# Four buffers of normalised rows, a new order at the end of attention, and output scatters from finished tiles

## The edit

There are four buffers of normalised rows and of places instead of two. The row number travels as an int32 in the last column of a row, so the scatter reads its indices from the gathered rows; the output tile is written into the place of the tile's transposed rows (`xt_all`), and no wait for a scatter stands on VectorE any more. The orders at the end of attention and in the pure tiles are new on TensorE, VectorE, ScalarE and GpSimd. The diff, cut to its core:

```diff
-        x1 = [sb(f"x1_{b}", [P, D + 1]) for b in range(B)]
+        x1 = [sb(f"x1_{i}", [P, D + 1]) for i in range(4)]
...
         iota_e = sb("iota_e", [P, E])
-        row_no = sb("row_no", [P, NH, 1])
+        row_no = sb("row_no", [P, NH, 1], I32)
...
         place_f = sb("place_f", [P, 1])
-        place = [sb(f"place{b}", [P, 1], I32) for b in range(B)]
+        place = [sb(f"place{i}", [P, 1], I32) for i in range(4)]
...
                 if within(m - 3, NH):
-                    store_lot(m - 3, 1 - g)
+                    store_lot(m - 3)
                 if within(m - 2, NH):
                     deviation(m - 2)
                 divide(2 * m)
-            def store_lot(n, b):
+            def store_lot(n):
+                i = n % 4
                 wait_alone(pool, pool_consts, 2, (placed, n + 1))
-                nc.gpsimd.indirect_dma_start(lots, bass.IndirectOffsetOnAxis(ap=place[b][:], axis=0), x1[b][:], None,
-                                             bounds_check=LOTS - 1, oob_is_err=True).then_inc(x1_out[b], 16)
+                nc.gpsimd.indirect_dma_start(lots, bass.IndirectOffsetOnAxis(ap=place[i][:], axis=0), x1[i][:], None,
+                                             bounds_check=LOTS - 1, oob_is_err=True).then_inc(x1_out[i], 16)
...
                     pool.wait_ge(pure_planned, 13)
-                    for b in range(B):
-                        pool.wait_ge(x1_out[b], 16 * (COUNTED // 2))
+                    for i in range(4):
+                        pool.wait_ge(x1_out[i], 16 * (COUNTED // 4))
                 if t == PURE:
                     pool.wait_ge(indices_ready, 1)
-                    for b in range(B):
-                        pool.wait_ge(x1_out[b], 16 * NR)
+                    for i in range(4):
+                        pool.wait_ge(x1_out[i], 16 * (NH // 4))
                 nc.gpsimd.indirect_dma_start(rows_all[:, t, :], None, lots, bass.IndirectOffsetOnAxis(ap=idx_from[:, t:t + 1], axis=0),
                                              bounds_check=LOTS - 1, oob_is_err=True).then_inc(rows_in[t], 16)
             divide(UNITS - 5)
-            store_lot(NH - 5, 1)
+            store_lot(NH - 5)
...
             gather(3)
-            gather(4)
+            store_lot(NH - 4)
             divide(UNITS - 1)
             deviation(NH - 2)
-            store_lot(NH - 4, 0)
+            gather(4)
             deviation(NH - 1)
-            store_lot(NH - 3, 1)
-            store_lot(NH - 2, 0)
-            store_lot(NH - 1, 1)
+            store_lot(NH - 3)
+            store_lot(NH - 2)
+            store_lot(NH - 1)
...
-            def scatter(t, i):
-                wait_alone(pool, pool_consts, 2, (idx_to_ready, t + 1), (y2_ready, t + 1))
-                nc.gpsimd.indirect_dma_start(out_rows, bass.IndirectOffsetOnAxis(ap=idx_to[i][:], axis=0), y2[i][:], None,
-                                             bounds_check=B * T - 1, oob_is_err=True).then_inc(y2_out[i], 16)
-            for t in range(PURE, PURE + 4):
+            def scatter(t):
+                wait_alone(pool, pool_consts, 2, (rows_in[t], 16), (y2_ready, t + 1))
+                nc.gpsimd.indirect_dma_start(out_rows, bass.IndirectOffsetOnAxis(ap=rows_all[:, t, D:D + 1].bitcast(I32), axis=0),
+                                             xt_all[:, t, :], None, bounds_check=B * T - 1, oob_is_err=True).then_inc(y2_out, 16)
+            AHEAD = PURE + 5
+            def scattered(k):
+                return 0 if k < 2 else k - 1 if k < 7 else min(k, TILES)
+            for t in range(PURE, AHEAD):
                 gather(t)
             for k in range(TILES):
                 deviation2(k)
-                if k + PURE + 4 < TILES:
-                    gather(k + PURE + 4)
-                scatter(k, k % 2)
+                if k + AHEAD < TILES:
+                    gather(k + AHEAD)
+                for t in range(scattered(k), scattered(k + 1)):
+                    scatter(t)
...
             act.wait_ge(pure_planned, 12)
-            fetch_pure(0)
+            pure = experts_of(pure_act_words, 0)
+            fetch(0, pure[0])
+            fetch(1, pure[1])
             keep_pure(0, 2, 1)
             hidden(0)
             outs(UNITS - 2, 1, 0)
             hidden(1)
-            fetch_pure(1)
+            pure = experts_of(pure_act_words, 1)
+            fetch(2, pure[0])
+            fetch(3, pure[1])
             outs(UNITS - 1, 1, 1)
-            keep_pure(2, PURE, 2)
-            for t in range(1, PURE):
-                for j in (2 * t, 2 * t + 1):
-                    hidden(j)
-                if t + 1 < PURE:
-                    fetch_pure(t + 1)
-                else:
-                    act.wait_ge(weights_turned, 1)
-                    nc.scalar.activation(expert_weight_t[:], ps_m[:, 0:P], ACT.Copy).then_inc(weights_t_ready, 1)
-                keep_sum(t - 1)
-            keep_sum(PURE - 1)
-            keep_turned(PURE)
+            hidden(2)
+            pure = experts_of(pure_act_words, 2)
+            fetch(4, pure[0])
+            keep_pure(2, 4, 2)
+            hidden(3)
+            fetch(5, pure[1])
+            keep_pure(4, PURE, 3)
+            keep_sum(0)
+            for j in range(4, PURE_JOBS):
+                hidden(j)
+                if j + 2 < PURE_JOBS:
+                    if j % 2 == 0:
+                        pure = experts_of(pure_act_words, j // 2 + 1)
+                    fetch(j + 2, pure[j % 2])
+                if j % 2:
+                    keep_sum((j - 3) // 2)
+            act.wait_ge(weights_turned, 1)
+            nc.scalar.activation(expert_weight_t[:], ps_m[:, 0:P], ACT.Copy).then_inc(weights_t_ready, 1)
             act.wait_ge(plan_ready, 1)
             pair = experts_of(act_words, 0)
             fetch(PURE_JOBS, pair[0])
             fetch(PURE_JOBS + 1, pair[1])
+            keep_sum(PURE - 1)
+            keep_turned(PURE)
...
-            def measure(n, r, b):
+            def residual(n, r, b):
                 dve.wait_ge(pe_y, n + 1)
                 dve.wait_ge(x_res_sem[b], 16 * r + 16)
                 nc.vector.tensor_tensor(z[:], ps_m[:, 0:P], x_res[b][:], ALU.add).then_inc(z_ready, 1)
+            def moments_of_z(n):
                 dve.wait_ge(z_ready, n + 1)
                 nc.vector.bn_stats(stats[:], z[:]).then_inc(stats_ready, 1)
+            def gather_moments(n):
                 dve.wait_ge(causal_set, 1)
                 dve.wait_ge(stats_ready, n + 1)
                 nc.vector.bn_aggr(mv[:], stats[:]).then_inc(mv_ready, 1)
-                after(dve, x1_out[b], 16 * r)
-                nc.vector.tensor_copy(x1[b][:, D:D + 1], row_no[:, bass.ds(n, 1), :].rearrange("p o d -> p (o d)"))\
+            def number_rows(n):
+                after(dve, x1_out[n % 4], 16 * (n // 4))
+                nc.vector.tensor_copy(x1[n % 4][:, D:D + 1].bitcast(I32), row_no[:, bass.ds(n, 1), :].rearrange("p o d -> p (o d)"))\
                     .then_inc(x1_ready, 1)
-            def norm(n, b):
+            def measure(n, r, b):
+                residual(n, r, b)
+                moments_of_z(n)
+                gather_moments(n)
+                number_rows(n)
+            def norm(n):
                 dve.wait_ge(rstd_ready, n + 1)
-                nc.vector.tensor_scalar(x1[b][:, 0:D], z[:], mv[:, 0:1], rstd[:, 0:1], ALU.subtract, ALU.mult).then_inc(x1_ready, 1)
+                nc.vector.tensor_scalar(x1[n % 4][:, 0:D], z[:], mv[:, 0:1], rstd[:, 0:1], ALU.subtract, ALU.mult).then_inc(x1_ready, 1)
             LINKS = 7
-            def group_rows(n, b, link):
+            def group_rows(n, link):
                 v = nc.vector
                 done = STAGES * n
                 if link == 0:
                     dve.wait_ge(x1_ready, 2 * n + 2)
                     after(dve, grouped, done)
-                    v.tensor_tensor(rt_sum[:], x1[b][:, 0:1], x1[b][:, 1:2], ALU.add).then_inc(grouped, 1)
+                    v.tensor_tensor(rt_sum[:], x1[n % 4][:, 0:1], x1[n % 4][:, 1:2], ALU.add).then_inc(grouped, 1)
...
             numerator(UNITS - 1, 1, 1)
+            place_rows(NH - 3)
             measure(NH - 2, NR - 1, 0)
-            place_rows(NH - 3, 1)
-            norm(NH - 2, 0)
-            for link in range(LINKS):
-                group_rows(NH - 2, 0, link)
-            measure(NH - 1, NR - 1, 1)
-            place_rows(NH - 2, 0)
-            norm(NH - 1, 1)
-            for link in range(LINKS):
-                group_rows(NH - 1, 1, link)
-            place_rows(NH - 1, 1)
+            norm(NH - 2)
+            group_rows(NH - 2, 0)
+            group_rows(NH - 2, 1)
+            group_rows(NH - 2, 2)
+            residual(NH - 1, NR - 1, 1)
+            group_rows(NH - 2, 3)
+            moments_of_z(NH - 1)
+            group_rows(NH - 2, 4)
+            gather_moments(NH - 1)
+            group_rows(NH - 2, 5)
+            group_rows(NH - 2, 6)
+            number_rows(NH - 1)
+            norm(NH - 1)
```

(79 more changed lines are left out.)

## The program it belongs to

```python
q = elu(x @ Wq) + 1;  k = elu(x @ Wk) + 1;  v = x @ Wv;  gate = sigmoid(x @ w_gate)
num = q . cumsum(k v^T over t);  den = q . cumsum(k over t)
x = layernorm(x + ((num / (den + 1e-6)) * gate) @ w_out)
h = mod(int(x[:, 0] + x[:, 1]), 8);  experts of a row: h and (h + 1) mod 8
y = sum over e of 0.5 * [e is an expert of the row] * (relu(x @ W1[e] + b1[e]) @ W2[e] + b2[e])
out = layernorm(x + y)
```

## Baseline

| what | value |
|---|---|
| time, median of 3 | 353.04 us (351.65 to 354.6) |
| profiled execution: time, span | 353.44 us, 351.7 us |
| TensorE matmul busy | 317.3 us (90%) |
| VectorE busy | 238.8 us (68%) |
| ScalarE busy | 198.9 us (57%) |
| GpSimd busy | 124.4 us (35%) |
| chain that ended last, by engine | PE 78%, DMA 6%, DVE 5%, issue 5%, POOL 2%, ACT 2% |

### One profiled run, no edit

How to read it: one execution, slowest core, us unless ns; L and a number is a source line. 1 busy time by engine, 2 the same in 40 slices (tenths; PEclk the granted TensorE clock), 3 DMA queues, 4 the chain that set the end, 5 groups by cost and what they waited for, 6 DMA issues and landing times.

```text
span 351.7 us, 14554 instructions
## 1 busy us (share of the span) xinstructions
PE 317.3 (90%) x5853; PEld 294.5 (84%) x5853; DVE 238.8 (68%) x844; ACT 198.9 (57%) x458; POOL 124.4 (35%) x181
## 2 busy tenths in 40 slices
PE   4999999999999999999999999887767898999950
PEld 3788999999999999999999999677667688899950
DVE  3875578778878777888788787762382268677750
ACT  4767565656655656566556556343436475765610
POOL 2606122232331422323323313443224026764553
PEclk9999999999999999999999999898968999999995
DMA  7999100100100100100100000000001001110000
GB/s 206 343 320 415 52 12 2 35 19 3 34 17 4 35 4 17 34 5 17 29 8 17 14 10 17 18 17 17 17 17 33 0 8 32 41 32 15 19 24 15
DMA packets 11697, 17.32 MB, mean 49 GB/s; under 512 B 1488, under 2 KB 7792, under 8 KB 11120
## 3 DMA queue, kind: packets, MB, share of 16 engines
q1 hardware_dynamic: 10096, 13.22, 11.9%
q0 software_dynamic: 1536, 3.17, 2.9%
HBM read 10.05 MB, written 6.33 MB: 47 GB/s over the span
## 4 chain that ended last, share of the span: by engine, by line
PE 78%; DMA 6%; DVE 5%; issue 5%; POOL 2%; ACT 2%; another core or an unknown queue 1%; POOLq 0%; ACTq 0%; SPq 0%; DVEq 0%
PE ps_p L1233 28%; PE ps_m L1382 9%; PE ps_p L1466 7%; PE ps_o L1299 6%; PE ps_o L1486 5%; PE ps_o L1312 5%; PE ps_s L1276 4%; PE ps_t L1288 4%; PE ps_t L1376 4%; DMA out_dram<-y,idx_to 3%; PE ps_m L1328 2%; PE ps_t L1328 2%; DMA lots<-x,place 1%; DMA rows_all<-lots,idx_from 1%; DVE expo L1157 1%
## 5 line engine op out<-in xcount | busy, mean ns | idle before, releaser
L454 POOL TENSOR_TENSOR og<-num,rden 128x512 f32<-128x512 f32 x32 | 33.6, 1051 | 130.2 <-DVE num L785 130.2
L579 ACT ACTIVATE expo<-ps_p 128x512 f32<-128x512 f32 x64 | 38.4, 600 | 51.5 <-PE ps_p L1233 51.4
L758 DVE SCALAR_TENSOR_TENSOR qk<-expo,relu 128x512 f32<-128x512 f32 x64 | 44.2, 708 | 15.8 <-ACT relu L580 15.5
L1466 PE MATMUL ps_p<-xt_all,w_now 128*128 (+1 forms) x312 | 43.6, 286 | 5.4 <-issue 2.0
L1466 PEld LDWEIGHTS ps_p<-xt_all,w_now 128*128 128x128 f32 x312 | 39.5, 199 | 7.0 <-issue 5.1
L1233 PE MATMUL ps_p<-xt_hi,w_hi 128*128 128x256 f32 x128 | 40.5, 317 | 2.0 <-DVE w_lo L1010 2.0
L580 ACT ACTIVATE relu<-ps_p 128x512 f32<-128x512 f32 x64 | 38.6, 603 | 0.0
L1233 PE MATMUL ps_p<-xt_lo,w_hi 128*128 128x256 f32 x128 | 37.1, 290 | 0.0
L1233 PE MATMUL ps_p<-xt_hi,w_lo 128*128 128x256 f32 x128 | 37.0, 289 | 0.0
L1382 PE MATMUL ps_m<-wo,ogt 128*128 128x128 f32 x256 | 35.1, 293 | 0.4 <-DVE z L811 0.4
L1233 PE MATMUL ps_p<-w_hi,xt_hi 128*128 128x256 f32 (+1 forms) x96 | 33.5, 349 | 0.4
(11 more groups left out here) (212 smaller groups left out, 848.5 us busy)
## 6 DMA issues: line engine op xcount, KB each, us to landing
lots<-rows_all SPq DMA_DIRECT2D x4, 1032.0 KB, 11.5
w_tab<-in_L_ffn_W_dram SPq DMA_DIRECT2D x1, 2048.0 KB, 10.1
x_in<-in_L_attn_x_dram SPq DMA_DIRECT2D x8, 128.0 KB, 2.9
w_full<-in_L_attn_w_qkv_dram SPq DMA_DIRECT2D x8, 128.0 KB, 3.1
x_res<-in_L_attn_x_dram SPq DMA_DIRECT2D x16, 64.0 KB, 1.9
w_full<-in_L_attn_w_qkv_dram SPq DMA_DIRECT2D x2, 256.0 KB, 4.6
w_full<-in_L_attn_w_gate_dram SPq DMA_DIRECT2D x2, 256.0 KB, 4.8
wo<-in_L_attn_w_out_dram SPq DMA_DIRECT2D x1, 512.0 KB, 6.2
```

Source lines behind the costliest of these rows:

```text
L454: nc.gpsimd.tensor_tensor(og[:], num[:], rden[:].broadcast_to([P, 2 * LOT, HD]), ALU.mult).then_inc(og_ready, 1)
L579: nc.scalar.activation(expo[f % 2][:], ps_p[f % 2][:], ACT.Exp)
L758: nc.vector.scalar_tensor_tensor(qk[:, LOT * g + f, :, :, :].rearrange("p a b t -> p (a b t)"), expo[f % 2][:], 1.0, relu[f % 2][:], ALU.m ...
L1466: last = nc.tensor.matmul(ps_p[i][:, f * P:f * P + P], w1_now[j % 4][:, f * P:f * P + P], rows, start=True, stop=True)
```

## On the chip

Run time went down by 3.6%.

The changed kernel takes 340.18 us (median of 10 runs, 338.79 to 343.53), the kernel before 353.02 us (median of 10). The ratio is 0.9642 with a 95% interval of 0.9609 to 0.9676. The profiled execution took 340.06 us, its span is 338.3 us. From its page: busy time of each engine, the granted clock in 40 slices, and the chain that ended last by engine.

What follows compares the result with a forecast made beforehand. TensorE was taken to limit most of the kernel, but a serial chain with waits and slow clock the end of attention. Sum: 353.0 - 12 (that stretch) - 1 (mixed stage) = 340 us, range 335 to 347.

Steps and rivals of the forecast that it cites:

- 17 of the 47 us from 240 to 287 us: End of attention to 287 us: some 17 us of TensorE's time are waits and slow clock; gain put at 12 us.
- a rank 5.5 us sooner: End of attention: with four buffers removing two VectorE waits, 7.2 us, the last tile's rank comes some 5.5 us sooner.
- 2.04 us for late weights: Pure jobs: TensorE no longer waits 2.04 us for weights fetched behind two hidden layers, thanks to the fixed order.
- The 1.5 us that the forecast lets come back: End of attention: about 1.5 us return as the reciprocal root on GpSimd and the second residual then end last.
- the plan behind the rank has slack: Behind the last rank: the plan has slack, so TensorE feels the sooner rank plus the fixed order; no size of its own.
- the scatters give 1 us: Mixed stage: the wait for a scatter to free its buffer goes; TensorE mostly had queued work, so 1 us is gained.
- The 4.29 us that the forecast calls a wait: Mixed stage: a wait of 4.29 us for a scatter to free its buffer, said to go.
- the tail keeps its length: Behind the last matmul: the tail is paced by GpSimd's scatters and keeps its length, so no gain.
- the new orders might stall the chain (358 us): Ranks and deviations: matmuls and stores put ahead stall the chain for 7 us or more, ending at 358 us; chance 0.04 slower.

## Looking back

### Why the prediction was right

The forecast was 340 us; 340.18 us were measured, a saving of 12.8 us. The main cause is that TensorE no longer stands still in front of the ranks of the last two tiles, and no longer runs the matmuls behind them at the lower clock. What held those ranks were two waits of VectorE, 3.68 and 3.56 us, for a store to free one of two row buffers: TensorE's queue stood behind them for 1.48 and 2.73 us, and behind the second the groups of eight matmuls took 1.91 to 2.07 us instead of 1.06 to 1.14. With four buffers put into the kernel of before and nothing else, it took 343.02 us instead of 351.9, so they alone give 8.9 us. They are not the only way: the new orders with two buffers, which leave one of the two waits, took 342.89 us. On top of these orders the four buffers add about 2.7 us, and the new order of the pure jobs is worth about 4.5 us in the full change; both numbers compare different sessions and are uncertain by about 1 us.

- *That 17 of the 47 us from 240 to 287 us were waits and slow clock, and 12 of them would come back.* Right in sum: between the rank of tile 13 and the first mixed job 39.88 us became 27.43, a gain of 12.45. But the steps that the forecast names, a rank 5.5 us sooner and 2.04 us for late weights, add up to 7.5 us; the rest of the 12 was put without a working, so that the sum comes this close is in part luck. The forecast did not say how much was clock. TensorE's busy time in this stretch fell from 30.69 to 23.41 us for about the same matmuls (204 and 206 in the trace), so 7.3 us came back as faster matmuls and 5.2 us as removed idle time. Of the 7.3 us, 1.4 are 16 matmuls of the output projection whose duration also varied between runs that left them alone.
- *That the rank of the last tile would come 5.5 us sooner.* About right: it came 7.5 us sooner, counted from the rank of tile 13, or 6.1 without the 1.4 us of varying clock. With the old scatters put back, which leaves the ranks alone, it came 5.9 us sooner at an output projection as slow as before. The 1.5 us that the forecast lets come back are there: VectorE waits 0.93 and 0.60 us for GpSimd's reciprocal root. Four buffers alone gave 4.5 us (13.38 instead of 17.89). With four buffers, the new order at the end of attention and the old order of the pure jobs it was 13.18 us, so what brings most of the rest is the order of the pure jobs: the old one held TensorE for late weights even before the last rank, 1.0 us.
- *That the plan behind the rank has slack.* Right before the change: VectorE stood 10.10 us until TensorE came to the plan's transposes. After it this slack is spent: the plan is on the chain, with 5.80 us of waiting.
- *That the fixed order of pure jobs takes away the 2.04 us for late weights.* It does, and it is worth more: with the old order put back the kernel took 344.72 us, about 4.5 us more. But new waits came, 1.46 us for ScalarE and 2.50 us before the first mixed job, so the stretch behind the last rank shrank only to 17.08 us. Four buffers with the old order already reach 17.77 there, since 4.2 of its 22 us were clock (TensorE busy 18.20 us before, 13.97 with four buffers): with the waits of the kernel before merely filled with matmuls that stretch fell to 17.66 us, and the kernel to 350.05 from 352.3 us, though work was added.
- *That the scatters give 1 us.* The mixed jobs took 0.7 us less; with the old scatters put back the kernel took 341.46 us. The size fits, but the intervals overlap, so it is not settled. The 4.29 us that the forecast calls a wait are the scatter itself on the chain; VectorE stood idle 1.40 us for it. And the 0.7 us holds a loss: the first matmuls of the mixed jobs took 1.6 us longer, partly at the lower clock (2.99 against 2.05 us and 1.79 against 1.13). At an equal clock the gain would be some 2.3 us, an estimate from these numbers.
- *That the tail keeps its length.* Right: 16.52 and 16.48 us.
- *That the new orders might stall the chain (358 us), the way to the other side.* They did not; with two buffers and the new orders the kernel took 342.89 us. Buffers and orders take away the same waits in part, and only the time of both together is a sum that one may claim.

The Trainium skill, "TensorE: Matmul & The Clock Gate", section "HAM oscillation — how this bites in real kernels", says that waits between bursts of matmuls throttle the array again, so that the next burst starts slow. This case's traces agree: behind the idle time of 2.73 us groups took 1.91 to 2.07 us, and with that place filled 1.06 to 1.14 us. Not every wait did it: with two buffers and the new orders, groups behind 1.98 us of idle time took 1.06 to 1.15 us.

### What to carry to other kernels

A wait of VectorE for a buffer can cost twice when TensorE's queue stands behind it, as it did here: once as idle time and once more in the matmuls that follow at the lower clock. The whole change gave 5.2 us of idle time back and 7.3 us of matmul time, of which 1.4 also vary by themselves. So count from the trace the matmuls at twice their usual duration as well as the gaps. When a change removes a wait both by a buffer and by a new order, do not add up what each is worth alone: here 8.9 and 9.0 us alone gave 12.8 us together.

### What had not been expected of the hardware

The clock's share between the rank of tile 13 and the first mixed job was larger than that of the idle time: 7.3 of 12.45 us, or 5.9 against 5.2 without the 1.4 us that varied. And 34 useless matmuls, 68 in the trace, made the kernel 0.6% faster.

In the changed kernel the transposes of the plan ended near 260.9 us and VectorE's copy of them began at 263.79; ScalarE's last pure layer began at 261.00 though its matmuls had ended at 259.6. The profile puts VectorE's wait to another core or an unknown queue, while GpSimd issued five gathers from 256.58 to 262.99 us. In the kernel before the copy followed at once. The gap stands in all three traces with the new order of the pure jobs, 2.87 us here, 2.94 us with two buffers and 1.68 us with the old scatters, and in each the copy began 0.8 to 1.0 us after GpSimd had ended its last gather; in the four with the old order the copy came 0.04 to 0.12 us behind the transposes. What the engines waited for was not tried and stays open.
